# Packed rows in the last scatter pass of a graph network kernel: 832 gathers for 880 tiles

## The diff under test

The backward pass reads the edges packed: row r holds edges 128r to 128r+127, without regard to blocks, 832 rows in 13 turns of 64 places. Tile n of block b reads row n - b, so that the last tile of a block and the first of the next may read the same row, with different one-hot matrices. The places are 64 (`packed`), TensorE loads each tile's place into a register, and waits for the number of rows that a group needs. SyncE turns landed gathers and finished tiles into two counters, `rows_landed` and `rows_free`. Earlier in the kernel, the edge records are read a second time in packed order, turned by TensorE and copied by ScalarE into `d_idx`. The forward pass is as it was. (`J` is 840, `SETS` 16, `ROW_TURNS` 13.)

```diff
+        PLACES = 64
+        SETS, ROW_TURNS = PLACES // GROUP, -(-J * P // P) // PLACES
+        packed = whole[:, NX:NX + PLACES * P].rearrange("p (r f) -> p r f", f=P)
...
 # SyncE, before the slots of the second layer
+            by_row, full = rec_d.rearrange("(r s) w -> r (s w)", s=P), J // P
+            flat_win = row_win.rearrange("p g s w -> p g (s w)")
+            sp.dma_start(flat_win[:, 0:full, :], by_row[0:full * P, :].rearrange("(g p) n -> p g n", p=P)).then_inc(S["row_win_in"], 16)
+            sp.dma_start(flat_win[0:J - full * P, full, :], by_row[full * P:J, :]).then_inc(S["row_win_in"], 16)
...
 # SyncE, in the last pass
+            with sp.Fori(0, ROW_TURNS) as i:
+                for g in range(SETS):
+                    sp.wait_ge(gd[g % RING], i * (GROUP * 16 * SETS // RING) + packed_before(g % RING) + GROUP * 16 * (g // RING + 1))
+                    sp.sem_inc(S["rows_landed"], GROUP)
+                    sp.wait_ge(S["mm"], i * PLACES + before_pass(3) + 8 + g * GROUP)
+                    sp.sem_inc(S["rows_free"], 1)
...
 # GpSimd, after the gathers of the third layer (further steps take the place modulo 64)
+            link(pool.tensor_tensor(place_of_tile, place_of_tile, blk_d[0:1, 0:TILES], ALU.subtract))
+            link(pool.tensor_scalar(rows_needed, last_of_group, 1.0, None, ALU.add))
...
-            gathers_by_groups(bwd_dram, before_pass(3))
+            with pool.Fori(0, ROW_TURNS) as i:
+                for u in range(PLACES):
+                    if u % RING == 0:
+                        pool.wait_ge(S["staged"], i * (PLACES // RING) + STAGED[4] + u // RING + 1)
+                    if u % GROUP == 0:
+                        pool.wait_ge(S["rows_free"], i * SETS + u // GROUP + 1)
+                        apart(pool, S["pool_waited"])
+                    pool.indirect_dma_start(out=packed[:, u, :], out_offset=None, in_=bwd_dram,
+                                            in_offset=bass.IndirectOffsetOnAxis(ap=stage_i[:, u // RING % 4, u % RING:u % RING + 1], axis=0)).then_inc(gd[u // GROUP % RING], 16)
...
+            pe.sem_inc(S["rows_free"], 3)
...
+            def packed_pass(slots, shift):
+                def octet(o, v):
+                    sums = octet_sums[(v + shift) % 3]
+                    pe.load(regs, slots[0:1, ds(o * RING, RING)])
+                    pe.load(row_regs, place_of_tile[0:1, ds(o * RING, RING)])
...
+                        if u % GROUP == 0:
+                            pe.wait_ge(S["one_hot"], n + GROUP)
+                            needed = pe.value_load(rows_needed[0:1, ds(o * 2 + u // GROUP, 1)], min_val=1, max_val=ROW_TURNS * PLACES)
+                            pe.wait_ge(S["rows_landed"], needed)
+                        b = pe.snap(regs[u], min_val=0, max_val=RING - 1)
+                        row = pe.snap(row_regs[u], min_val=0, max_val=PLACES - 1)
+                        mm = pe.matmul(sums[:, ds(b, 1), :].rearrange("p b f -> p (b f)"), oh[:, place, :],
+                                       packed[:, ds(row, 1), :].rearrange("p r f -> p (r f)"), start=False, stop=True, skip_group_check=True)
...
 # TensorE and ScalarE, before the node sums of the second layer
+            pe.wait_ge(S["row_win_in"], 32)
+            for g in range(TG):
+                n = min(P, J - g * P)
+                mm = pe.transpose(bank[6 if g < 4 else 0][:, g % 4 * P:g % 4 * P + n], row_win[0:n, g, :, 0], ident[0:n, 0:n])
+            mm.then_inc(S["pe_chain"], 1)
...
+            act.wait_ge(S["pe_chain"], 6)
+            act.activation(d_idx[:, 0:512], bank[6][:, :], ACT.Relu)
+            act.activation(d_idx[:, 512:J], bank[0][:, 0:J - 512], ACT.Relu)
...
-            scatter_pass(4, 3, blk_d, OCT % 3)
+            packed_pass(blk_d, OCT % 3)
...
 # ScalarE, in the last pass
-            stage_pass(d_idx, 3)
+            stage(d_idx, 3 * RING, 3)
+            with act.Fori(0, ROW_TURNS * PLACES // (4 * RING) - 1) as i:
+                for v in range(4):
+                    act.wait_ge(S["rows_landed"], i * (4 * RING) + (v + 1) * RING)
+                    stage(d_idx, i * (4 * RING) + (v + 4) * RING, v)
```

More of the change, by code:

```diff
@@ L153, in build @@
         by_groups = lambda p, r: THIRD_BASE + GROUP * 16 * (FULL_TURNS + (r < REST_GROUPS)) * (1 + p)
+        packed_before = lambda r: by_groups(1, r) if r < GROUPS else THIRD_BASE
         octet_sums = [psum[:, RING * P * s:RING * P * (s + 1)].rearrange("p (b f) -> p b f", f=P) for s in range(3)]
@@ L161, in build @@
         NX = NBE * D
-        big = sb("big", [P, 3 * NBE * D // 2])
+        BIG = 3 * NBE * D // 2
+        whole = sb("big", [P, BIG + 2 * RING * (D + 1)])
+        big = whole[:, 0:BIG]
         x_sb = big[:, 0:NX].rearrange("p (b f) -> p b f", f=D)
@@ L206, in build @@
         diffs = [spare(2 * SLOTS + 3 * TC + T * k, T) for k in range(2)]
-        ring = sb("ring", [P, 2 * RING * (D + 1)])
+        ring = whole[:, BIG:BIG + 2 * RING * (D + 1)]
+        PLACES = 64
+        SETS, ROW_TURNS = PLACES // GROUP, -(-J * P // P) // PLACES
+        packed = whole[:, NX:NX + PLACES * P].rearrange("p (r f) -> p r f", f=P)
+        row_win = ring[:, 512:512 + TG * 512].rearrange("p (g s w) -> p g s w", g=TG, w=WORDS)
         gbuf = ring[:, 0:RING * (D + 1)].rearrange("p (r f) -> p r f", f=D + 1)
@@ L217, in build @@
         h7t = ring[:, 8 * D + 8:10 * D + 8].rearrange("p (q n) -> p q n", q=2)
-        tmp_q = ring[:, 2 * RING * (D + 1) - 2 * D:].rearrange("p (q n) -> p q n", q=2)
         x3_k = [ring[:, 10 * D + 8 + 512 * k:10 * D + 8 + 512 * (k + 1)] for k in range(2)]
@@ L272, in build @@
                                 for a, w in ((0, 6), (24, 2), (32, 1)))
+        place_of_tile = d_norm[0:1, 0:TILES].bitcast(I32)
         stage_i = sb("stage_i", [P, WIDE, RING], I32)
@@ L277, in build @@
         wbuf = sb("wbuf", [P, 1536])
+        tmp_q = wbuf[:, 2 * D:4 * D].rearrange("p (q n) -> p q n", q=2)
         gru_rows = wbuf[0:6, 4 * D:6 * D].bitcast(BF16)
@@ L310, in build @@
         zeros = gate_bc
+        rows_needed = gate_rows[0:1, 0, 0:TILES // GROUP].bitcast(I32)
+        row_scratch = [ring[0:1, TC * k:TC * k + TILES] for k in range(2)]
+        assert E <= ROW_TURNS * PLACES * P <= J * P and PLACES - 4 * GROUP >= NB - 1
         pairs_in = lambda a: a.rearrange("p (k n) -> p k n", n=2 * D)
@@ L328, in build @@
         l2_c l2_acc sqrt_in sqrt_out x2_done x2_mul x2_stat x2_agg x2_std x2_inv x2_out sp_waited p_diff p_high p_mid g_agg g_t1 g_a1 g_ab g_rz g_n
-        g_tanh g_xn g_ms1 g_std1 g_ms2 g_std2 g_done gru_in x2t_in x2t_out x3_done x_bias f_out f_bias y_sum y_stat y_agg y_std y_inv y_out w5_in y_ready""".split()
+        g_tanh g_xn g_ms1 g_std1 g_ms2 g_std2 g_done gru_in x2t_in x2t_out x3_done x_bias f_out f_bias y_sum y_stat y_agg y_std y_inv y_out w5_in y_ready
+        rows_landed rows_free row_win_in""".split()
         S = {n: sem(n) for n in names}
@@ L725, in _ @@
             link(pool.memset(zero_row[:, :], 0.0))
+            rows, whole_sets = row_scratch
+            link(pool.iota(place_of_tile, pattern=[[1, TILES]], base=0, channel_multiplier=0))
+            link(pool.tensor_tensor(place_of_tile, place_of_tile, blk_d[0:1, 0:TILES], ALU.subtract))
+            last_of_group = place_of_tile.rearrange("p (g r) -> p g r", r=GROUP)[:, :, GROUP - 1:GROUP].rearrange("p g r -> p (g r)")
+            link(pool.tensor_scalar(rows_needed, last_of_group, 1.0, None, ALU.add))
+            link(pool.tensor_copy(rows, place_of_tile))
+            link(pool.tensor_scalar(whole_sets, rows, 1.0 / PLACES, (0.5 - PLACES / 2) / PLACES, ALU.mult, ALU.add))
+            link(pool.tensor_scalar(whole_sets, whole_sets, ROUND, None, ALU.add))
+            link(pool.tensor_scalar(whole_sets, whole_sets, ROUND, None, ALU.subtract))
+            link(pool.tensor_scalar(whole_sets, whole_sets, -float(PLACES), None, ALU.mult))
+            link(pool.tensor_tensor(rows, rows, whole_sets, ALU.add))
+            link(pool.tensor_copy(place_of_tile, rows))
             for k, blk in enumerate((blk_s, blk_d)):
@@ L740, in _ @@
             regs = [pe.alloc_register(f"pe_blk{j}") for j in range(8)]
+            row_regs = [pe.alloc_register(f"pe_row{j}") for j in range(8)]
             slot_regs = regs + [pe.alloc_register(f"pe_blk{j}") for j in range(8, BATCH)]
             pe.sem_inc(S["mm"], 8)
+            pe.sem_inc(S["rows_free"], 3)
             pe.sem_inc(S["sort_mm"], 3)
@@ L896, in scatter_pass @@
                     octet(FULL_TURNS, v)
+            def packed_pass(slots, shift):
[3 more added lines that the diff above has]
+                    pe.load(row_regs, place_of_tile[0:1, ds(o * RING, RING)])
+                    pe.wait_ge(S["accd"], o * RING + before_pass(3) + 4 - 2 * RING)
+                    for h in range(2):
+                        pe.matmul(bank[(v + shift) % 3 * 2 + h][:, :].rearrange("p (b f) -> p b f", f=P), zero_row,
```

(13 more changed lines are left out.)

## The computation

```python
def _L3_gnn_ref(x, edge_index, W_f, W_b, bias_param):
    ...
    col, row = (ei[0], ei[1])
    in_deg = jax.ops.segment_sum(w, col, num_segments=n_nodes)
    out_deg = jax.ops.segment_sum(w, row, num_segments=n_nodes)
    ew = _inv_sqrt(out_deg)[row] * w * _inv_sqrt(in_deg)[col]
    mf = (x @ W_f.T)[row] * ew[:, None]
    y_forward = jax.ops.segment_sum(mf, col, num_segments=n_nodes)
    mb = (x @ W_b.T)[col] * ew[:, None]
    y_backward = jax.ops.segment_sum(mb, row, num_segments=n_nodes)
    y = jnp.concatenate([y_forward, y_backward], axis=-1) + bias_param
    return y
...
x = _layernorm(x + _L3_gnn_ref(...), axis=-1)
```

## The kernel as it stood

| | us |
|---|---|
| median of 3 runs | 7041.7 (7039.99 to 7042.25) |
| profiled execution, its own time | 7030.23 |
| its span in the profile | 7028.5 |
| backward pass, first to last start of a gather | 5862.1 to 6964.0 |
| busy: TensorE, VectorE, GpSimd, ScalarE | 4886.3, 4004.0, 4281.9, 2212.8 |

### One profiled run, no edit

One profiled execution on the slowest core, in us unless ns is written; L12 is line 12 of the kernel. 1 busy time (PEld: TensorE's weight loads), 2 busy tenths in 40 slices (PEclk: granted clock), 3 DMA queues, 4 the chain that ended last, 5 costly groups with the idle time before them and its releaser, 6 DMA issues. The chain is left out here.

```text
span 7028.5 us, 109321 instructions
## 1 busy us (share of the span) xinstructions
PE 4886.3 (70%) x21773; PEld 3443.5 (49%) x21774; DVE 4004.0 (57%) x9278; ACT 2212.8 (31%) x4093; POOL 4281.9 (61%) x4466
## 2 busy tenths in 40 slices
PE   5455555679999998998888887994555554555553
PEld 3333333447777775676555555553333333333332
DVE  7766666647777775986777775662332222332224
ACT  3333333438888882014333333540000000000000
POOL 1376666727777774004777775006777777777774
PEclk8577667889999998669999999995555555555555
DMA  3133333334333331333333335112221113221222
GB/s 98 44 100 98 97 97 97 105 99 121 104 103 103 104 103 30 99 126 121 105 105 105 105 105 127 34 31 65 65 64 53 53 53 51 52 52 53 52 53 70
DMA packets 292434, 579.79 MB, mean 82 GB/s; under 512 B 86843, under 2 KB 160903, under 8 KB 292169
## 3 DMA queue, kind: packets, MB, share of 16 engines
q0 software_dynamic: 184128, 466.71, 24.9%
q1 hardware_dynamic: 108168, 111.80, 5.2%
HBM read 534.69 MB, written 49.91 MB: 83 GB/s over the span
## 5 line engine op out<-in xcount | busy, mean ns | idle before, releaser
L887 PE MATMUL bank<-ring,oh 128*128 128x128 f32 x3520 | 910.6, 440 | 1094.5 <-DMA ring<-fwd_table,stage_i 558.2
L887 PEld LDWEIGHTS bank<-ring,oh 128*128 128x128 f32 x3520 | 783.5, 328 | 1355.8 <-issue 1355.8
L613 POOL DMA_INDIRECT ring<-h_table,stage_i x880 | 852.4, 969 | 376.9 <-issue 190.4
L631 POOL DMA_INDIRECT ring<-fwd_table,stage_i x880 | 830.6, 944 | 327.0 <-issue 264.8
L631 POOL DMA_INDIRECT ring<-bwd_table,stage_i x880 | 831.8, 945 | 274.3 <-issue 203.6
L1304 ACT ACTIVATE ring<-big 128x889 f16<-128x889 f16 x840 | 873.9, 1041 | 197.8 <-PE bank L965 161.6
L1876 DVE TENSOR_TENSOR acc<-bank,acc 128x1024 f32 x220 | 269.6, 1225 | 987.1 <-PE bank L887 987.1
L965 PE MATMUL bank<-ring,big 128*128 128x445 f16 (+1 forms) x3360 | 773.8, 352 | 0.0
L915 PE MATMUL bank<-big,oh 128*128 128x257 f32 x1072 | 421.9, 559 | 355.5 <-ACT big L1255 219.1
L661 POOL DMA_INDIRECT big<-x_and_degree,stage_i x536 | 507.9, 948 | 187.7 <-issue 118.1
L954 PE MATMUL bank<-ring,oh 128*128 128x256 f32 x1760 | 563.3, 403 | 55.4 <-DVE oh L1845 51.9
(11 more groups left out here) (452 smaller groups left out, 8379.9 us busy)
## 6 DMA issues: line engine op xcount, KB each, us to landing
acc<-places_in_block SPq DMA_DIRECT2D x74, 384.0 KB, 3.5
ring<-h_table,stage_i POOLq DMA_INDIRECT x880, 2.7
ring<-fwd_table,stage_i POOLq DMA_INDIRECT x880
ring<-bwd_table,stage_i POOLq DMA_INDIRECT x880
big<-x_and_degree,stage_i POOLq DMA_INDIRECT x536, 2.8
h_table<-hq SPq DMA_DIRECT2D x50, 128.0 KB, 1.7
x_table<-ring SPq DMA_DIRECT2D x25, 256.0 KB, 2.1
x_turned<-turned SPq DMA_DIRECT2D x25, 256.0 KB, 2.0
```

Of the source, the lines that this page charges most:

```text
L613: pool.indirect_dma_start(out=gbuf[:, u % RING, 0:width], out_offset=None, in_=table, in_offset=bass.IndirectOffsetOnAxis(ap=stage_i[:, v, ...
L631: pool.indirect_dma_start(out=last_rows[:, u, :], out_offset=None, in_=table, in_offset=bass.IndirectOffsetOnAxis(ap=stage_i[:, v, u % RIN ...
L887: mm = pe.matmul(sums[:, ds(b, 1), :].rearrange("p b f -> p (b f)"), oh[:, place, :], last_rows[:, v * RING + u, :], start=False, stop=Tru ...
```

## A guess before measuring

The prediction took GpSimd's issue of gathers to bound the last pass: 7041.7 - 60 for fewer gathers + 4 for added costs = 6986 us, 8 times in 10 between 6974 and 7008.

## On the chip

Change in run time: -0.86%.

| | before | after |
|---|---|---|
| median of 3 runs, us | 7041.7 | 6981.22 (6979.83 to 6981.97) |
| profiled execution: its own time, its span | 7030.23, 7028.5 | 6981.97, 6980.1 |
| gathers of the backward pass, first to last start | 5862.1 to 6964.0 | 5871.4 to 6915.5 |
| busy: TensorE, VectorE, GpSimd, ScalarE | 4886.3, 4004.0, 4281.9, 2212.8 | 4899.9, 4002.3, 4261.3, 2212.6 |

The change saves 60.5 us of the median; the ratio is 0.9914, with a 95% interval of 0.9892 to 0.9937.

A forecast was written before the change was run, and what follows sets the result against it.

The forecast's parts named there:

- the 4 us that the forecast added for SyncE and for reading the records again: Costs added to the kernel's time: 1 us for the SyncE hop, about 3 us ahead of the node sums.
- 48 gathers at 1.254 us, 60 us less: In the last pass, taking 48 gathers off GpSimd, the limiting engine, at 1.254 us each saves 60 us.
- TensorE keeps up, with some 4.4 us to spare in an octet (eight tiles) of 9.5 us: Last pass: 110 octets in 1041 us leave TensorE some 4.4 us each for the added loads and computed address.
- its own five terms: TensorE's octet before, last pass: DMA waits of 1.93 and 3.02 us, two groups of 2.07, clearing banks 1.03.
- The strongest way to the slower side: Last pass: three added loads taking 5.5 us make octets 10.5 us, kernel about 7,100; slower by over 0.2% given 0.07.
- The way through SyncE costs once, at the end, 1 us: Last pass: places freed and announced through SyncE; the hop should cost only once, at the end, 1 us.
- Reading the records again, 3 us ahead of the node sums: Ahead of the node sums: seven TensorE transposes at 0.27 us and two ScalarE copies at 0.6, about 3 us.
- GpSimd's arithmetic on places is hidden: GpSimd's arithmetic on places lies in a stage without gathers, so it should be hidden.

## Afterwards

### Why the prediction was right

The main cause: in the backward pass GpSimd issues one gather after the other, each of 0.944 us with 0.30 us of idle time before the next, and does nothing else; the pass lasts as long as its gathers. The change gathers 832 times in place of 880. In two profiles in which the gather took the same 944 ns, the gathers of the pass spread over 1101.9 us before and 1042.0 us after, 59.9 us less, of a median that fell by 60.5 us (59.2 us in a second comparison on one chip). Two kernels show that it is this number. With 880 gathers of the old tiles in the new 64 places, with the new counters and loads kept and the records not read again, the kernel took 7041.03 us against 7039.46 before. With 36 gathers left out of the old kernel, and nothing else of the change, it took 46.3 us less, 1.29 us for each. It is not the moving of the bytes that sets the step: in the profile before, the 880 gathers from `q_table`, with rows of 1,024 bytes in place of 512, took 1100.8 us from the first start to the last, 1.252 us each.

Point by point, of a forecast of 6986 us (6974 to 7008) against 6981.22 measured. The miss of 5 us is about the 4 us that the forecast added for SyncE and for reading the records again, which the medians do not show.

- *48 gathers at 1.254 us, 60 us less.* Right in mechanism and size: 59.9 us, at a step of 1.254 us before and after.
- *TensorE keeps up, with some 4.4 us to spare in an octet (eight tiles) of 9.5 us.* Right. After the change it stood idle for 422.2 us before its groups of four tiles and 54.8 us before clearing the banks, over 110 octets: 4.3 us. Before the change its waits for rows in this pass came to 533.5 us. The 111 us between the two waits are, within 2 us, the 58 us by which the pass is shorter and the 55 us that TensorE now stands before the clearing instead. An octet of the pass before was given as 9.97 us; its own five terms add to 10.1, and eight steps of 1.254 us are 10.0. Nothing else in the forecast rests on it.
- *The strongest way to the slower side, register loads that hold TensorE until the kernel takes about 7,100 us.* It did not happen. With each of these loads made three times the kernel took 6979.86 us, against 6980.27 beside it. An octet that found its rows landed then took TensorE, nearly always, 8.1 to 8.6 us, against 5.9 us with the loads made once. So four extra loads of eight registers and four extra single ones cost 2.2 to 2.6 us, where the slower way needed 5.5 us for three, and they fit into time in which TensorE had to wait.
- *The way through SyncE costs once, at the end, 1 us.* Right in kind, and less in size: from the start of the last gather to the end of the span it took 64.5 us before and 64.6 and 65.0 us in two profiles after.
- *Reading the records again, 3 us ahead of the node sums.* Not confirmed, and not ruled out. The seven transposes did take 1.67 us in line before the node sums. But from the store of the places that these sums read to their last load it took 250.9 us in the kernel before, and 251.0, 252.1 and 251.0 us in three profiles with the second reading. The medians show nothing either: from the kernel with 880 gathers in the new places, which does not read the records again, to the changed kernel the time falls by 60.8 us, and 48 gathers account for 60. Against that, the backward pass began later in every profile with the second reading: at 5865.5 against 5862.1 us where a gather took 944 ns, and at 5871.4 and 5873.1 against 5866.3 and 5868.9 us where it took 947. In the latter four, 1.4 to 5.0 us of that delay were there before the second reading began (the places were stored at 2827.3 and 2830.4 us, against 2825.4 and 2825.9). What the second reading costs in the end, up to some 3 us, stays open.
- *GpSimd's arithmetic on places is hidden.* Right: its steps stand ahead of the clearing of `acc`, and GpSimd's wait for VectorE there went from 326.5 to 309.8 us.

The two profiles first compared differ by 48.4 us of span only. Most of the missing 12 us goes with the length of a gather, not with the change. In the one after, every gather pass took 947 to 949 ns a gather, unchanged passes too, in place of 944 to 946 in the one before, whose 7030.23 us lies below all 16 other runs of that kernel; 3 ns over the 3,528 gathers that the change leaves alone are 10.6 us. A profile of the changed kernel at 944 ns had a span of 6972.5 us, 56.0 us below.

The Trainium skill, "Perfetto Trace Analysis", section "DMA Instruction — SWDGE (GPSIMD)", says that the recorded end of such a gather is when GpSimd has written its last descriptor, not when the data has moved. The trace agrees: the last gather of the changed kernel was recorded from 6915.48 for 0.94 us, and the matmuls that waited for it began at 6919.46 us, 3.0 us after that end. From issue to landing these gathers took 2.5 us (median), twice the step from one to the next. So the bound was rightly read from GpSimd's starts, one after the other, and not from the landings, which overlap.

### What to carry to other kernels

Where one engine issues back to back, divide the stage by its starts: the step times the number of instructions removed is the gain, as long as the next engine has more waiting per turn than the change adds to it. A wait that is never longer than the usual gap between two instructions may cost nothing, whatever engine the profile names: here 64.0 us of waits for TensorE, each of 0.30 us, went away with more places, and no time was won. A load that fits into a wait shows no price there; look for a turn in which the engine did not have to wait. And before a difference between two profiles is charged to the change, compare an instruction that the change leaves alone.

### What the runs showed of the hardware

- The same gather took one of two durations in a profile, through all passes alike: medians of 944 to 946 ns in two profiles, 947 to 949 ns in four others, one kernel (the changed one) showing both. Over the some 4,400 gathers of the kernel, 3 ns are 13 us, more than the 6.6 us between the fastest and the slowest of 13 runs of the kernel before. What sets it was not tried.
- A gather's time on GpSimd hardly depended on the length of its rows: 946 ns (median) with rows of 1,024 bytes from `q_table`, 944 ns with rows of 512 bytes from `bwd_table`, both in the profile of the kernel before, and 880 of either took 1100.8 and 1101.9 us.
- Loads of registers cost TensorE time only where it had no wait to hide them in: four loads of eight registers and four single loads added to an octet made it 2.2 to 2.6 us longer where the rows had landed (8.1 to 8.6 us against 5.9), and left the kernel's time as it was (6979.86 us against 6980.27), since GpSimd gave eight tiles in 9.5 us.
